# A four-layer scan and attention kernel: a four-tile convolution in the fronts, du turned by transposes, and the second layer's diagonal sets on ScalarE

## The chip, the cores and the metric

The kernel runs on one core of a Trainium2 chip. The metric is the device time of the whole program in microseconds (us), lower is better. TensorE is called PE, VectorE DVE, ScalarE ACT, GpSimd POOL, and SP is the queue that issues the transfers.

## The reference, cut to what matters

The input x is 4 images of 64x64 positions with 128 channels, all float32. Four layers follow one another. Layers 0 and 1 are the ones that the change touches; the change leaves layers 2 and 3 (pairwise attention, linear attention, and two sets of experts) as they are.

```python
# layers 0 and 1, on the group-normed x of each image (L = 4096 positions, 256 inner channels)
xc, z = jnp.split(x @ w_in, 2, axis=-1)
xc = depthwise_conv_3x3(xc, conv_w) + conv_b
u  = silu(xc)
# four scans over the positions: by rows, by columns, and both reversed
# (layer 1 visits the image in windows of 16x16); state h has 16 entries per channel
def step(h, inp):
    h = h * exp(delta * A) + (delta * u)[..., None] * B
    return h, einsum('gdn,gn->gd', h, C)
# B, C and delta come from a projection of u; delta goes through softplus
y = sum of the four scans, put back in image order, + u * D for each
y = layernorm(y) * silu(z)
x = x + y @ w_out
```

## The kernel before

Channels lie on the 128 partitions; `h` is one of the two halves of the 256 inner channels, and a chunk is T = 512 positions (8 image rows), so an image has 8 chunks. For each image and each of the two layers the program runs three stages, with a barrier of all engines between them: a front, a scan stage and a back. After both layers comes the attention of that image, and after all four images the tail (experts and linear attention).

The **front** (`dve_front`, `pe_front`, `act_front`) norms the image, projects it (`xn`, 16 matmuls of 512 columns a front), copies the projection into the padded image `ypad`, convolves, and applies silu into `V`. The half h = 0 is convolved by PE: for each chunk 9 matmuls of 128x128 weights (`diag`: the identity times one tap of the weights) and 512 columns add into PSUM bank 6 or 7. The half h = 1 is convolved by DVE, 4 blocks of 1024 positions with 9 operations each, into `acc`. ACT takes silu of both kinds in the order `turns`. In layer 0 DVE then starts `Y` as `V` times a weight for each channel, 4096 positions for each half. In layer 1 it makes four `skip` matrices. A load of ACT's function table ends the front on ACT.

The **scan stage** has 32 steps (`st`): 4 directions k times 8 chunks. Layer 0 goes round the four directions within a chunk, so that only each fourth step needs a new projection, delta and B (`opens`, `coming`); in layer 1 each step is such a one, and the directions follow one another, 8 steps each. Each step has 16 substeps n, each of which handles a pair of tiles of 128x512. In each substep ACT makes two decays (`decays`, L537), PE spreads the input for the scans with 32 small matmuls of 64x64 tiles (`inputs`, L392, two trace records for each), DVE runs two scans (L613), POOL weighs the result with C (`weigh`, L716), and PE adds it over the states (`ysum`, L414). DVE adds the step's result into `Y` (`keep_y`, L642 or L638) in the next step at n = 3.

The weights of `inputs` are `duT`, the product du = delta * u with positions on partitions. POOL makes du for the next step after its substep 6 (`Pool.inputs`, L694; L683 for the column directions of layer 1). PE turns it ahead of its substep 12 (`turn_du`, called at n = 10, L369), and ACT copies it out of PSUM (L514, n = 11). The moving operand of `inputs` is D, 16 sets of four diagonal blocks of B (`diagonal`). By the table `by_pool`, ACT makes most of the sets with four instructions each (L477), POOL some with one instruction each (L704). In the first step of a stage POOL makes the odd sets; in later steps of layer 1 it makes sets 0 and 15. `built` says at which substep a set is made: set n - 2 of the next step at n of this one, and sets 14 and 15 of the step itself at n = 0 and 1. At n = 0 to 3 ACT also does the softplus work of the next step (`abs_relu`, `exp`, `log`, `square`), POOL adds `small` (L673) after n = 3, and DVE finishes with `softplus_max` and `softplus_add` after n = 6 and 7 (L593, L598).

The order on each engine is the order in which the code above is written; no scheduler moves anything. Buffers bound how far engines run apart: 6 decay tiles (NA), 4 pairs of scan results (NHS), 6 weighed tiles (NGS), and two PSUM buffers for the spread input.

## Time and profile before

| | us |
|---|---|
| median of 3 runs | 18033.1 (18027.1 to 18037.32) |
| the profiled execution | 18027.1, its span 18025.1 |
| PE busy | 15012.2 (83% of the span) |
| ACT busy | 13995.2 (78%) |
| DVE busy | 13619.0 (76%) |
| POOL busy | 10867.5 (60%) |

Busy shares are means over stages of different kinds. The stages of the first image stand one behind the other in the trace: front of layer 0 up to 113.8 us, scan stage up to about 1462, back up to about 1535, front of layer 1 up to 1632.2, scan stage up to about 3087, back up to about 3167, attention up to about 4530. The other three images repeat them, and the tail ends the program. The rows of the trace count two records for each float32 matmul, and one for a transpose.

### The profile page before, as it was taken

How to read it: one execution, taken by the hardware profiler on the slowest of the kernel's cores; microseconds unless marked ns; L12 is line 12 of the kernel's file. 1: busy time of each engine (PE TensorE's matmuls, PEld its weight loads, DVE VectorE, ACT ScalarE, POOL GpSimd, SP SyncE). 2: the span in 40 equal slices, each digit the busy share in tenths (PEclk: the TensorE clock that was granted, in tenths of full speed). 3: DMA queues.
4: the chain of work that ended last, by engine and by line, in shares of the span. 5: the costliest groups of instructions: out<-in, count | busy, mean ns of one | idle time of the engine just before them, and what ended most of it. 6: DMA issues, size and time to landing. Idle time of an engine off the chain costs nothing. (4 is left out here: it accounts for less than half of the span.)

```text
span 18025.1 us, 718816 instructions
## 1 busy us (share of the span) xinstructions
PE 15012.2 (83%) x323012; PEld 8219.5 (46%) x323012; DVE 13619.0 (76%) x14016; ACT 13995.2 (78%) x23911; POOL 10867.5 (60%) x5044
## 2 busy tenths in 40 slices
PE   8888998777898898777888899877798889877777
PEld 4554554333554555333455455433355455533333
DVE  8997998445998899643899799844599889964333
ACT  5775997996775889799577689799677588979933
POOL 7995998002997899300799599800299789930000
PEclk9999999888999999988999999988899999998887
DMA  1221222000221222000122122200022122200033
GB/s 52 62 62 48 75 76 64 1 1 25 62 62 49 68 72 77 25 1 3 54 60 62 49 74 77 63 1 1 25 61 62 50 67 73 78 25 1 5 118 126
DMA packets 489934, 909.32 MB, mean 50 GB/s; under 512 B 87060, under 2 KB 93862, under 8 KB 483256
## 3 DMA queue, kind: packets, MB, share of 16 engines
q1 hardware_dynamic: 486840, 863.21, 16.1%
q8 instruction: 2535, 41.53, 1.0%
q14 instruction: 559, 4.58, 0.1%
HBM read 656.30 MB, written 38.80 MB: 39 GB/s over the span
## 5 line engine op out<-in xcount | busy, mean ns | idle before, releaser
L716 POOL TENSOR_TENSOR arena<-xT,arena 128x1024 f32<-128x1024 f32 x4096 | 9608.0, 2400 | 278.1 <-DVE xT L613 215.1
L613 DVE TENSOR_TENSOR_SCAN xT<-arena,ps 128x512 f32<-128x512 f32 x7168 | 8595.1, 1262 | 342.9 <-issue 230.1
L537 ACT ACTIVATE arena<-arena,na 128x512 f32<-128x512 f32 x8192 | 5707.1, 716 | 1953.9 <-DVE xT L613 1920.8
L392 PEld LDWEIGHTS ps<-arena 64*64 64x64 f32 x262144 | 4352.3, 138 | 3909.0 <-DVE xT L613 2441.2
L392 PE MATMUL ps<-arena 64*64 64x64 f32 x262144 | 4916.2, 225 | 1059.3 <-DVE xT L613 979.3
L414 PE MATMUL ps<-arena,pair 128*64 128x512 f32 x16384 | 4291.0, 624 | 17.4 <-POOL arena L716 17.4
L1281 POOL TENSOR_SCALAR_AFFINE_SELECT arena<-arena 128x128 f32<-128x128 f32 x128 | 49.3, 385 | 4345.3 <-ACT arena L1204 4345.3
L1176 PE MATMUL ps<-arena,w2pick 128*32 128x512 f32 (+3 forms) x13824 | 1811.0, 667 | 932.9 <-ACT arena L1204 785.1
L1219 ACT ACTIVATE arena<-VY,arena 128x2048 f32<-128x2048 f32 (+41 forms) x1536 | 2073.3, 1423 | 110.6 <-PE ps L1176 108.3
L1260 DVE COPY arena<-ps 128x512 f32<-128x512 f32 (+2 forms) x576 | 356.1, 644 | 1836.4 <-PE ps L1152 1836.4
L1176 PEld LDWEIGHTS ps<-arena,w2pick 128*32 128x32 f32 x13824 | 438.8, 125 | 2188.1 <-issue 929.5
L477 ACT ACTIVATE arena<-pair,arena 128x64 f32<-128x64 f32 x5408 | 1416.0, 335 | 0.0
L613 DVE TENSOR_TENSOR_SCAN xT<-arena,zero,ps 128x512 f32<-128x512 f32 x1024 | 1230.4, 1262 | 159.3 <-PE ps L392 94.9
L414 PEld LDWEIGHTS ps<-arena,pair 128*64 128x64 f32 x16384 | 916.2, 137 | 900.3 <-issue 600.7
L673 POOL TENSOR_TENSOR arena<-arena 128x1024 f32<-128x1024 f32 x160 | 383.8, 2399 | 1241.5 <-ACT arena L507 1241.5
L477 ACT ACTIVATE arena<-anti,arena 128x64 f32<-128x64 f32 x3584 | 941.5, 335 | 0.0
L1214 ACT ACTIVATE VY<-VY 128x6144 f32<-128x6144 f32 (+5 forms) x192 | 938.2, 4887 | 0.0
L1214 ACT ACTIVATE arena<-arena 128x6144 f32<-128x6144 f32 (+5 forms) x192 | 938.1, 4886 | 0.0
L1245 DVE TENSOR_SCALAR VY<-VY,arena 128x1536 f32<-128x1536 f32 (+15 forms) x768 | 680.2, 949 | 220.4 <-PE ps L1176 220.4
L1245 DVE TENSOR_SCALAR arena<-VY,arena 128x1536 f32<-128x1536 f32 (+15 forms) x768 | 678.6, 947 | 27.6 <-ACT VY L1194 20.7
L1176 PE MATMUL ps<-VY,w2pick 128*32 128x512 f32 (+3 forms) x4608 | 512.7, 579 | 152.3 <-ACT VY L1214 151.8
L1160 PE MATMUL ps<-VY,arena 128*128 128x129 f32 x4224 | 573.5, 282 | 75.8 <-DVE arena L1260 75.8
(228 smaller groups left out, 12198.4 us busy)
## 6 DMA issues: line engine op xcount, KB each, us to landing
arena<-c_rows_dram SPq DMA_DIRECT2D x4096, 128.0 KB, 2.9
arena<-arena SPq DMA_DIRECT2D x640, 256.0 KB
arena<-in_u_dram SPq DMA_DIRECT2D x64, 1024.0 KB, 7.3
residual_dram<-xT SPq DMA_DIRECT2D x10, 2048.0 KB, 6.7
xT<-residual_dram SPq DMA_DIRECT2D x48, 256.0 KB, 5.5
xT<-in_xT_dram SPq DMA_DIRECT2D x4, 2048.0 KB, 8.0
xT<-in_xT_dram SPq DMA_DIRECT2D x32, 256.0 KB, 5.3
xT<-residual_dram SPq DMA_DIRECT2D x4, 2048.0 KB, 7.9
```

Of the source, the lines that this page charges most:

```text
L392: m = e.matmul(b[HP * x:HP * x + HP, u, at:at + HP], duT[HP * r:HP * r + HP, it % 2, j, g * HP:g * HP + HP], D[HP * r:HP * r + HP, 2 * q + ...
L414: m = e.matmul(ps[HP * u:HP * u + HP, Y0 + h, :], pair[:, :], G[:, 2 * (i % NGS) + u, :], start=(q == 0), stop=(q == NQ - 1))
L477: i = e.activation(D[:, n, x, :], anti[:, :] if st.turn_b else pair[:, :], ACT.Copy, scale=BTs[:, p % 2, NS * x + n:NS * x + n + 1])
L537: e.activation(decay[:, j % NA, :], turned(d) if st.turn_b else d, ACT.Exp, scale=w["na"][:, st.kw, g, q:q + 1]).then_inc(a_ready, 1)
L613: e.tensor_tensor_scan(H[:, 2 * (i % NHS) + h, :], decay[:, j % NA, :], b_pair(i)[:, h, :], first, ALU.mult, ALU.add).then_inc(scan_done, 1)
L673: e.tensor_tensor(du[:, :, :], tmp[:, :, :], du[:, :, :], ALU.subtract).then_inc(w_done, 1)
L716: e.tensor_tensor(G[:, 2 * (i % NGS):2 * (i % NGS) + 2, :], H[:, 2 * (i % NHS):2 * (i % NHS) + 2, :], c.to_broadcast([P, 2, T]), ALU.mult) ...
L1160: o = e.matmul(ps[:, 6, 0:P + 1], scoresT[:, (z % 4) * T + y * P:(z % 4) * T + y * P + P], tok[:, 4 * z + y, :], start=(z == 0 and y == 0) ...
L1176: m = e.matmul(ps[32 * c:32 * c + 32, x, 0:n], w2pick[:, u, :], tanh[u][:, c, x * T:x * T + n], start=(u == 0), stop=(u == 3))
L1214: i = e.activation(t, t, ACT.Tanh)
L1219: i = e.activation(tanh[u][:, c, 0:n], a_g[:, a.off:a.off + n], ACT.Tanh, bias=f_bias[:, f:f + 1])
L1245: e.tensor_scalar(tanh[u][:, c, 0:a.N], a_g[:, a.off:a.off + a.N], f_bias[:, f:f + 1], None, ALU.add).then_inc(summed, 1)
```

## The change

There are three edits.

1. `by_pool` keeps only the first step of a stage: sets 0 and 15 of the later steps of layer 1 go from POOL to ACT.
2. POOL stores du in blocks of 64 positions (`blocks`), so that 128 neighbouring columns hold what the turn puts on partitions. It does so with two instructions of 512 elements a step, or with four of 256 in the column directions of layer 1, where one of 1024 or two of 512 stood. `turn_du` turns it with 8 transposes of 128x128 in place of 16 matmuls of 128x64 weights and 128 columns.
3. In the fronts PE convolves with four 64x64 tiles. A window is now 1024 positions (two chunks) of one half: each tap takes four matmuls of 512 columns, one for each pair of a row half r and a column half x. The chunk x ^ r goes to bank `conv_bank(n) + (x ^ r)`, and its channels come out with the halves swapped where x and r differ, so silu reads that chunk with two instructions of 64 partitions. PE takes five windows (`by_pe`: all four of h = 0, and the last of h = 1), DVE three (`by_dve`). `diag` holds both halves, 18 matrices of 64 columns. In layer 0 ACT starts the second half of `Y[:, 0]`.

```diff
-        diag = region("a", 9 * P).rearrange("p (a t) -> p a t", a=9)
+        diag = region("a", 2 * 9 * HP).rearrange("p (h a t) -> p h a t", h=2, a=9)
...
         def by_pool(ly, p, n):
-            return n % 2 == 1 if p == 0 else ly == 1 and n in (0, 15)
+            return p == 0 and n % 2 == 1
...
+        def blocks(v):
+
+            return v.rearrange("p (j r t) -> p j r t", r=2, j=4)
...
             def turn_du(s, st, prepped):
                 e = s.e
-                e.wait_ge(du_done, st.it + 1)
+                e.wait_ge(du_done, 2 * st.it + 2)
                 e.wait_ge(delta_done, prepped)
                 for j in range(4):
                     for h in range(2):
-                        for r in range(2):
-                            at = 2 * P * r + HP * j
-                            m = e.matmul(ps[HP * r:HP * r + HP, M0 + j // 2, (j % 2) * 2 * P + h * P:(j % 2) * 2 * P + h * P + P],
-                                         du[:, h, at:at + HP], ident[:, :], start=True, stop=True)
+                        m = e.transpose(ps[:, M0 + j // 2, (j % 2) * 2 * P + h * P:(j % 2) * 2 * P + h * P + P],
+                                        du[:, h, j * P:j * P + P], ident[:, :])
                 m.then_inc(dut_ps, 1)
...
-                d, o = delta[:, st.p % 2], du[:, :, :]
-                if ly == 1 and st.k % 2:
-                    for h in range(2):
-                        i = e.tensor_tensor(o[:, h, :].rearrange("p (g w h) -> p g w h", g=2, w=16),
-                                            d[:, h, :].rearrange("p (g w h) -> p g w h", g=2, w=16), order(1, 1, st.nat, h), ALU.mult)
-                else:
-                    u = V[:, :, st.nat * T:st.nat * T + T]
-                    if st.k % 2:
-                        u = V[:, :, :].rearrange("p s (h w) -> p s w h", w=W)[:, :, st.nat * ROWS:st.nat * ROWS + ROWS, :]
-                        d, o = d.rearrange("p s (a b) -> p s a b", a=ROWS), o.rearrange("p s (a b) -> p s a b", a=ROWS)
+                for h in range(2):
+                    u = order(ly, st.k % 2, st.nat, h)
+                    d = delta[:, st.p % 2, h, :]
+                    o = blocks(du[:, h, :])
+                    if len(u.shape) == 4:
+                        for r in range(2):
+                            i = e.tensor_tensor(o[:, :, r, :].rearrange("p j (w h) -> p j w h", w=4),
+                                                d[:, 2 * P * r:2 * P * r + 2 * P].rearrange("p (j w h) -> p j w h", j=4, w=4),
+                                                u[:, r].rearrange("p (j w) h -> p j w h", j=4), ALU.mult)
+                    else:
+                        u = u.rearrange("p (r j t) -> p r j t", r=2, j=4) if len(u.shape) == 2 else u.rearrange("p (r j) t -> p r j t", r=2)
+                        o, d = o.rearrange("p j r t -> p r j t"), d.rearrange("p (r j t) -> p r j t", r=2, j=4)
                         if ly == 0 and st.back:
-                            u = u[:, :, ::-1, ::-1]
-                    elif ly == 0 and st.back:
-                        u = u[:, :, ::-1]
-                    i = e.tensor_tensor(o, d, u, ALU.mult)
-                i.then_inc(du_done, 1)
+                            u = u[:, ::-1, ::-1, ::-1]
+                        i = e.tensor_tensor(o, d, u, ALU.mult)
+                    i.then_inc(du_done, 1)
...
-        CP = 4
-
-        turns = [(0, 0), (1, 0), (0, 1), (1, 1), (0, 2), (0, 3), (1, 2), (0, 4), (1, 3), (0, 5), (0, 6), (0, 7)]
...
-            return of(q, turns.index((h, c)), NCH + CP)
+        by_pe = [(0, 0), (0, 1), (1, 3), (0, 2), (0, 3)]
+        by_dve = [0, 1, 2]
+        NPE, NDVE = len(by_pe), len(by_dve)
+
+        turns = [(0, 0), (1, 0), (0, 1), (1, 1), (1, 3), (0, 2), (1, 2), (0, 3)]
...
+        def silu_of(q, h, p):
+            return of(q, turns.index((h, p)), len(turns))
...
+        def conv_bank(n):
+
+            return (6, 0)[n % 2]
...
-            for tap in range(9):
-                i = e.tensor_scalar(diag[:, tap, :], ident[:, :], w["cw"][:, 0, tap:tap + 1], None, ALU.mult)
+            for h in range(2):
+                for tap in range(9):
+                    i = e.tensor_scalar(diag[:, h, tap, :], pair[:, :], w["cw"][:, h, tap:tap + 1], None, ALU.mult)
             i.then_inc(diag_done, 1)
...
+            e.wait_ge(cvd_done, of(q, 9 * NDVE - 1, 9 * NDVE))
             if ly == 0:
-                for n, h in enumerate((1, 0)):
-                    if h == 0:
-                        e.wait_ge(cv_done, of(q, NCH - 1, NCH))
-                    else:
-                        e.wait_ge(cvd_done, of(q, 9 * CP - 1, 9 * CP))
-                    e.wait_ge(silu_done, silu_of(q, h, (NCH, CP)[h] - 1))
-                    e.tensor_scalar(Y[:, h, :], V[:, h, :], dall[:, h:h + 1], None, ALU.mult).then_inc(yi_done, 1)
+                for h, n in ((1, by_pe.index((1, 3))), (0, NPE - 1)):
+                    e.wait_ge(cv_done, of(q, n, NPE))
+                    e.wait_ge(silu_done, of(q, turns.index((1, 2) if h else (0, 3)), len(turns)))
+                    x = L if h else L // 2
+                    e.tensor_scalar(Y[:, h, 0:x], V[:, h, 0:x], dall[:, h:h + 1], None, ALU.mult)
             else:
-                e.wait_ge(cv_done, of(q, NCH - 1, NCH))
-                e.wait_ge(cvd_done, of(q, 9 * CP - 1, 9 * CP))
+                e.wait_ge(cv_done, of(q, NPE - 1, NPE))
                 for d in range(2):
...
-            for c in range(NCH):
-                e.wait_ge(pad_done, of(q, 2 * min(c + 1, NCH - 1), 2 * NCH))
-                if c >= 2:
-                    e.wait_ge(silu_done, silu_of(q, 0, c - 2))
+            for n, (h, p) in enumerate(by_pe):
+                e.wait_ge(pad_done, of(q, 2 * min(2 * p + 2, NCH - 1) + h, 2 * NCH))
+                if n >= 2:
+                    e.wait_ge(silu_done, silu_of(q, *by_pe[n - 2]))
+                settled(e)
                 for tap in range(9):
-                    a = ROWS * c + tap // 3
-                    m = e.matmul(ps[:, 6 + c % 2, :], diag[:, tap, :], padv[:, 0, a:a + ROWS, tap % 3:tap % 3 + W],
-                                 start=(tap == 0), stop=(tap == 8))
+                    for r in range(2):
+                        for x in range(2):
+                            c = 2 * p + (x ^ r)
+                            a = ROWS * c + tap // 3
+                            m = e.matmul(ps[HP * x:HP * x + HP, conv_bank(n) + (x ^ r), :], diag[HP * r:HP * r + HP, h, tap, :],
+                                         padv[HP * r:HP * r + HP, h, a:a + ROWS, tap % 3:tap % 3 + W], start=(tap == 0), stop=(tap == 8))
                 m.then_inc(cv_done, 1)
...
-            def silu(dst_h, row, rows, src, bias):
+            def silu(h, row, rows, src, bias, chans=slice(0, P)):
 
                 if ly == 0:
-                    e.activation(V[:, dst_h, row * W:(row + rows) * W], src, ACT.Silu, bias=bias).then_inc(silu_done, 1)
+                    return e.activation(V[chans, h, row * W:(row + rows) * W], src, ACT.Silu, bias=bias)
+                hg, wh = row // 16, row % 16
+                v = V[chans, h, hg * 1024:hg * 1024 + 1024].rearrange("p (g a b) -> p a g b", g=4, a=16)
+                return e.activation(v[:, wh:wh + rows], src.rearrange("p (a g b) -> p a g b", a=rows, g=4), ACT.Silu, bias=bias)
+
+            for h, p in turns:
+                if (h, p) in by_pe:
+                    n = by_pe.index((h, p))
+                    e.wait_ge(cv_done, of(q, n, NPE))
+                    silu(h, ROWS * 2 * p, ROWS, ps[:, conv_bank(n), :], w["cb"][:, h:h + 1])
+                    for x in range(2):
+                        to = slice(HP * (1 - x), HP * (1 - x) + HP)
+                        i = silu(h, ROWS * (2 * p + 1), ROWS, ps[HP * x:HP * x + HP, conv_bank(n) + 1, :], w["cb"][to, h:h + 1], to)
+                    i.then_inc(silu_done, 1)
                 else:
-                    hg, wh = row // 16, row % 16
-                    v = V[:, dst_h, hg * 1024:hg * 1024 + 1024].rearrange("p (g a b) -> p a g b", g=4, a=16)
-                    e.activation(v[:, wh:wh + rows], src.rearrange("p (a g b) -> p a g b", a=rows, g=4),
-                                 ACT.Silu, bias=bias).then_inc(silu_done, 1)
-
-            for h, c in turns:
-                if h == 0:
-                    e.wait_ge(cv_done, of(q, c, NCH))
-                    silu(0, ROWS * c, ROWS, ps[:, 6 + c % 2, :], w["cb"][:, 0:1])
-                else:
-                    e.wait_ge(cvd_done, of(q, 9 * c + 8, 9 * CP))
-                    silu(1, 16 * c, 16, acc[:, c % 2, :], 0.0)
+                    n = by_dve.index(p)
+                    e.wait_ge(cvd_done, of(q, 9 * n + 8, 9 * NDVE))
+                    silu(1, 16 * p, 16, acc[:, n % 2, :], 0.0).then_inc(silu_done, 1)
+            if ly == 0:
+                e.wait_ge(silu_done, of(q, len(turns) - 1, len(turns)))
+                e.activation(Y[:, 0, L // 2:L], V[:, 0, L // 2:L], ACT.Copy, scale=dall[:, 0:1])
```

On PE, the convolution in the front of layer 0 (VY holds the padded image, arena `diag`), before:

```order
42 L883 MATMUL ps<-VY,arena 128x512 x18
43 L880 ISA
44 L883 MATMUL ps<-VY,arena 128x512 x9
45 L880 REGISTER_ALU
46 L883 MATMUL ps<-VY,arena 128x512 x9
```

and now, with the start of the scan stage behind it:

```order
42 L892 MATMUL ps<-VY,arena 64x512 x72
43 L883 REGISTER_ALU
44 L892 MATMUL ps<-VY,arena 64x512 x36
45 L883 REGISTER_ALU
46 L892 MATMUL ps<-VY,arena 64x512 x36
47 L883 REGISTER_ALU
48 L892 MATMUL ps<-VY,arena 64x512 x36
49 L258 ISA
```

Eight chunks of 9 matmuls (the last four stand behind the first rows) have become five windows of 36.

On ACT in a step of layer 1, from `abs_relu` (L489, L490; now L491) to `square` (L507; now L508), before:

```order
1400 L490 ACTIVATE arena<-ps 128x1024
1401 L477 ACTIVATE arena<-pair,arena 128x64 x4
1402 L537 ACTIVATE arena<-arena,na 128x512 x2
1403 L495 ACTIVATE arena<-arena 128x1024
1404 L537 ACTIVATE arena<-arena,na 128x512 x2
1405 L469 ACTIVATE arena<-ps 128x64
1406 L501 ACTIVATE ps<-arena 128x1024
1407 L537 ACTIVATE arena<-arena,na 128x512 x2
1408 L507 ACTIVATE arena<-arena 128x1024
```

and now:

```order
1448 L491 ACTIVATE arena<-ps 128x1024
1449 L478 ACTIVATE arena<-pair,arena 128x64 x4
1450 L538 ACTIVATE arena<-arena,na 128x512 x2
1451 L496 ACTIVATE arena<-arena 128x1024
1452 L478 ACTIVATE arena<-pair,arena 128x64 x4
1453 L538 ACTIVATE arena<-arena,na 128x512 x2
1454 L470 ACTIVATE arena<-ps 128x64
1455 L502 ACTIVATE ps<-arena 128x1024
1456 L478 ACTIVATE arena<-pair,arena 128x64 x4
1457 L538 ACTIVATE arena<-arena,na 128x512 x2
1458 L508 ACTIVATE arena<-arena 128x1024
```

Two more sets of four stand between `exp` and `square`, one ahead of `log` and one behind it.

On POOL in the same steps, before:

```order
125 L704 TENSOR_TENSOR arena<-pair,arena 128x256
126 L716 TENSOR_TENSOR arena<-xT,arena 128x1024
127 L704 TENSOR_TENSOR arena<-pair,arena 128x256
128 L716 TENSOR_TENSOR arena<-xT,arena 128x1024
129 L673 TENSOR_TENSOR arena<-arena 128x1024
130 L716 TENSOR_TENSOR arena<-xT,arena 128x1024 x3
131 L694 TENSOR_TENSOR arena<-arena,VY 128x1024
```

and now:

```order
122 L717 TENSOR_TENSOR arena<-xT,arena 128x1024 x13
123 L674 TENSOR_TENSOR arena<-arena 128x1024
124 L717 TENSOR_TENSOR arena<-xT,arena 128x1024 x3
125 L695 TENSOR_TENSOR arena<-arena,VY 128x2x4x64 x2
```

The two sets (L704) have gone from POOL, and du is made by two instructions.

## Rows read from the trace of the kernel before

**Rows 1.** Busy time per stretch: layer 1 by direction (k 0 to 3), then layer 0.

```profile
core 0: us, PE busy (x) PEld busy (x) DVE busy (x) ACT busy (x) POOL busy (x), PEclk, DMA share, GB/s
1713.79:2015.53 301.74, 281.19 (x8107) 168.75 (x8100) 292.60 (x294) 280.85 (x673) 301.74 (x142) 1.00 0.28 78
2106.48:2384.67 278.19, 257.58 (x6949) 147.63 (x6942) 259.80 (x252) 243.73 (x577) 263.64 (x126) 0.98 0.26 72
2429.23:2686.34 257.11, 229.73 (x6928) 140.78 (x6920) 251.05 (x258) 240.30 (x577) 257.11 (x119) 1.00 0.28 78
2773.47:3047.91 274.44, 242.66 (x6933) 146.29 (x6924) 259.32 (x258) 240.56 (x572) 264.37 (x129) 0.95 0.26 73
187.29:1425.75 1238.46, 1112.39 (x33835) 683.65 (x33824) 1202.13 (x1006) 879.56 (x1916) 1215.62 (x519) 0.97 0.21 61
```

**Rows 2.** Timeline of the front of layer 0: start, length, engine, line [idle before].

```profile
29.91 1.85 DVE L825 TENSOR_SCALAR arena<-ident,cw 128x128 f32<-128x128 f32 x9
...
48.55 61.97 PE L883 MATMUL ps<-VY,arena 128*128 128x512 f32 x144
...
91.07 1.06 ACT L904 ACTIVATE VY<-arena 128x1024 f32<-128x1024 f32 x1 [3.00 <-DVE arena L846]
...
110.56 0.69 ACT L904 ACTIVATE VY<-ps,cb 128x512 f32<-128x512 f32 x1 [7.04 <-PE ps L883]
111.26 1.28 ACT L1854 ACT_TABLE_LOAD   x1
111.28 2.35 DVE L855 TENSOR_SCALAR VY<-VY,dall 128x4096 f32<-128x4096 f32 x1 [16.76 <-ACT VY L904]
113.82 1.06 PE L340 MATMUL ps<-VY,wx 128*41 128x256 f32 x8 [3.30 <-DVEq L258]
```

**Rows 3.** Timeline of the end of layer 1's front and the first turn behind it.

```profile
1630.10 0.69 ACT L908 ACTIVATE VY<-ps,cb 128x512 f32<-128x512 f32 x1 [7.04 <-PE ps L883]
...
1632.27 1.06 PE L340 MATMUL ps<-VY,wx 128*41 128x256 f32 x8 [2.21 <-ACTq L258]
...
1649.00 3.27 PE L369 MATMUL ps<-ident,arena 128*64 128x128 f32 x32 [10.67 <-POOL arena L694]
```

**Rows 4.** PE and DVE around a turn and substep in layer 1, column direction.

```profile
2316.57 1.97 PE L369 MATMUL ps<-ident,arena 128*64 128x128 f32 x32
2318.47 1.16 PE L392 MATMUL ps<-arena 64*64 64x64 f32 x64
...
2319.56 1.94 PE L414 MATMUL ps<-arena,pair 128*64 128x512 f32 x8
2319.75 1.28 DVE L613 TENSOR_TENSOR_SCAN xT<-arena,ps 128x512 f32<-128x512 f32 x1 [0.53 <-issue]
```

**Rows 5.** Timeline of PE in the attention: eight transposes of 128x128.

```profile
3298.02 1.09 PE L1152 MATMUL ps<-ident,arena 128*128 128x128 f32 x8
```

**Rows 6.** Groups by line in layer 1, direction 0 (seven steps): busy, mean ns.

```profile
L477 ACT ACTIVATE arena<-pair,arena 128x64 f32<-128x64 f32 x392 | 103.0, 335 | 0.0
...
L704 POOL TENSOR_TENSOR arena<-pair,arena 128x256 f32<-128x256 f32 x14 | 10.2, 728 | 0.0
```

**Rows 7.** Who waited for whom, layer 1, direction 1: total us, times, longest.

```profile
DVE xT L613 <- issue: 13.4, 31, 0.7
```

**Rows 8.** The same in layer 1, direction 0.

```profile
ACT arena L537 <- DVE xT L613: 15.6, 34, 0.6
```

**Rows 9.** Timeline of POOL making du: row and column direction.

```profile
1858.31 2.50 POOL L694 TENSOR_TENSOR arena<-arena,VY 128x1024 f32<-128x1024 f32 x1
...
2308.45 3.01 POOL L683 TENSOR_TENSOR arena<-arena,VY 128x512 f32<-128x512 f32 x2 [0.40 <-DVE arena L598]
```

**Rows 10.** PE and DVE in direction 3 after an idle time, then that stretch.

```profile
2867.73 1.99 PE L392 MATMUL ps<-arena 64*64 64x64 f32 x64 [2.90 <-DVE xT L613]
...
2873.66 1.28 DVE L613 TENSOR_TENSOR_SCAN xT<-arena,ps 128x512 f32<-128x512 f32 x1 [1.23 <-ACT arena L537]
...
2867.73:2875.40 7.67, 7.67 (x140) 4.46 (x140) 6.44 (x8) 6.66 (x18) 7.65 (x4) 0.61 0.11 36
```

13 lines of the change are left out of this document (5 added, 8 removed).

## The prediction

> **What bounds the kernel now.** I read the stages first, then each engine's busy time within a stage, then the timeline where an engine waits. In the scan stages the four engines are all close to full, so the shares of the whole program say little. In layer 1 the directions differ [rows 1]. Direction 0: seven steps in 301.74 us, 43.1 us a step; POOL is busy for all of it, DVE for 292.60 (1.3 us idle a step), ACT for 280.85 (3.0 us idle a step). Direction 2: 257.11 / 6 = 42.9 us a step, POOL again without a gap. Directions 1 and 3: 278.19 / 6 = 46.4 and 274.44 / 6 = 45.7 us a step; POOL has 2.4 and 1.7 us idle a step, ACT 5.7, and DVE has 3.1 and 2.5. There DVE with its waits sets the pace. In layer 0 a step takes 1238.46 / 30 = 41.3 us, with 0.8 us idle on POOL and 1.2 us on DVE.
>
> The waits on DVE named "issue" [rows 7] are waits for PE: after the turn (1.97 us) PE makes the next spread input from 2318.47 for 1.16 us, to 2319.63, and DVE, 0.53 us idle, starts at 2319.75 [rows 4]. PE works in order, so each thing that it does besides `inputs` and `ysum` late in a step pushes on DVE.
>
> The fronts are simpler. The convolution on PE runs from 48.55 for 61.97 us without a gap, and silu, the start of `Y` and the barrier hang on its end; DVE's share is done by 91.07 [rows 2]. In layer 1 the last silu starts at 1630.10, and the scan stage at 1632.27 [rows 3]. So PE bounds the fronts alone.
>
> **The fronts, edit 3.** Removed: 144 records in 61.97 us, 0.430 us each [rows 2]. Added: 5 windows x 36 matmuls = 360 records of the same 512 columns. Nothing in the trace shows 512 columns on four 64x64 tiles. The nearest rows: `ysum`, two tiles side by side, takes 8 records in 1.94 us, whose last one needs some 0.2 us to drain, so 0.43 us for each two; `inputs`, four 64x64 tiles, takes 64 records of 64 columns in 1.16 us [rows 4], less the same 0.2 is 0.015 us each, where 64 of 512 columns of a lone record would be 0.054. That is 3.6 at a time. With four at a time the convolution takes 360 / 4 x 0.430 = 38.7 us, with 3.6 it takes 43.0. I take 38.7, since what a small matmul pays once weighs less over 512 columns. Gain 23.3 us.
>
> What is lost around it: DVE makes 18 weight matrices of 64 columns in place of 9 of 128 (1.85 us [rows 2]), and the projection waits behind it; by elements it costs nothing more, by count 1.85 more; I take 1.25, as small operations are mostly fixed cost. Behind the last window stand three silus in place of one. The old one is 0.69 us; the three overlap a little, 1.9 together, +1.2. In layer 0 ACT then copies 2048 elements for `Y`: a 1024-element silu takes 1.06 [rows 2], so 1.9 us; its table load (1.28) comes after that, where before it lay beside DVE's 2.35. Before: from the last silu to DVE's end 111.28 + 2.35 - 110.56 = 3.1 us; now 1.9 + 1.9 + 1.3 = 5.1, +2.0 for layer 0. Layer 1 pays the +1.2. DVE's three blocks end some 11 us before its four did and PE's last window starts after them, so DVE is not next; PE never waits for silu, which has a window of 7.7 us for its 1.9. Net: 23.3 - 1.25 - 2.0 = 20.0 us for layer 0, 23.3 - 1.25 - 1.2 = 20.8 for layer 1, times 4 images = **163 us**.
>
> **The turn, edit 2.** Before: 32 records in 1.97 us [rows 4]; after: 8 transposes in 1.09 us, as in the attention [rows 5]. PE gains 0.88 us in each of 256 steps. At a stage's start the turn is on the path and slow (3.27 us [rows 3]); 8 transposes at double their 1.09 would save 1.1, at 1.09 they save 2.2; I take 1.5, times 8 stages = **12 us**. Within the steps the gain counts only where DVE waits for PE. Directions 1 and 3 have most of that: 13.4 us in six steps of direction 1 [rows 7], 2.2 a step. I take 0.8 us a step there and 0.6 in direction 3. Bounds: nothing, and 1.7 where the backlog behind the turn goes as well. In layer 0 POOL has only 0.8 us a step to give; I take 0.3 of it, bounds 0 and 0.7, times 32 steps x 4 = **38 us**.
>
> POOL pays for the blocks: 2 x 512 elements instead of 1024, which took 2.50 us; the 2 x 512 of the column directions took 3.01 [rows 9], with the same count of elements read in another order. I take no change, since a set of 256 elements (0.73 us [rows 6]) against 1024 in 2.50 shows little fixed cost. If each instruction added 0.1, the four of directions 1 and 3 would cost 0.2 a step where POOL has idle time; if the blocks cost as much as the columns do, 0.5 a step in the row directions would eat that gain.
>
> **The diagonal sets, edit 1.** POOL loses two sets a step: 10.2 us for 14 [rows 6], 1.46 at most, 1.2 without the overlap. Its need in direction 0 falls from 43.1 to 41.9. DVE needs 41.8 and its waits. ACT gains two sets of four: 103.0 us for 98 sets is 1.05 each [rows 6], 1.9 to 2.1 a step. Its busy time goes from 40.1 to 42.1, and its waits for PE (some 0.5) remain. So in directions 0 and 2 ACT is next, at about 42.5, with all three engines within 2%. I take 0.4 us a step off direction 0 and 0.5 off direction 2; bounds 0 and 0.8. Does ACT come late within a step? The sets stand between `exp` and `square`. ACT waits for DVE to free decay tiles in 34 places in seven steps of direction 0 [rows 8]: it has all six tiles in store then, some 7 us of scans, and a delay of 1.9 is made up before DVE feels it. In directions 1 and 3 ACT has 5.7 us idle a step, which hide both sets. `square` itself comes 1.9 us later, and POOL's `small` waits for it; POOL runs several us behind there. Layer 1 in all: (0.4 + 0.8 + 0.5 + 0.6) x 8 steps x 4 images = **74 us**.
>
> **Sum.** 163 + 12 + 38 + 74 = 287 us off the profiled execution's 18027.1 gives 17740; the median of the runs shown is 6 us above it, so 17746.
>
> **Rivals.**
> (a) The fronts pay and the scan stages do not: what POOL gives, ACT takes, and the turn's 0.88 us is lost in PE's waits for DVE. For it: three engines within 2% of each other. Against: DVE's waits after the turn are plain in the rows. Time: 18033 - 163 - 12 = 17858.
> (b) The four tiles run two at a time, since the row halves r = 0 and r = 1 of one window write the same bank, though other partitions of it. `inputs` does not show this: its row halves write different banks. Then 360 / 2 x 0.430 = 77.4 us, 38.7 more than forecast in each of 8 fronts: 17746 + 310 = 18056. The Trainium skill, in TensorEngine Tiling (Array Packing), Restrictions and Gotchas, says that different row tiles cannot access the same PSUM bank at the same time; this is that rule. The Trainium skill's page PSUM — Partial Sum Buffer, on PSUM bank collisions, reads the conflict by bank and group of partitions, and the edit keeps those apart; no run here shows either.
> (c) Slower: transposes leave PE looking idle, and its clock falls in every step behind the turn. The place where the clock falls now: after 2.90 us of idle time `inputs` took 1.99 us in place of 1.16, the granted clock was 0.61 of 2.4 GHz over 7.67 us, and DVE lost 1.23 us [rows 10]. Behind a turn stand also the projection and delta's matmuls, so DVE would lose 1.2 to 3.8 us a step, say 2.5, x 256 = 640: 18033 - 175 + 640 = 18498. It decides from 0.7 us a step (175 / 256). Against it: a turn is 1.1 us between bursts of other matmuls, and in the attention eight transposes ran in 1.09 [rows 5]. The rule stands in the Trainium skill, TensorE: Matmul & The Clock Gate, PE-mode transpose: transposes do not count as busy in the same way.
> (d) ACT is late after all, and its 1.9 us fall on DVE in the 128 steps of layer 1: 243 us lost, with the fronts and 38 of layer 0 kept: 18033 - 213 + 243 = 18063.
>
> **Chances.** Forecast 0.62, (a) 0.20, (b) 0.06, (c) 0.04, (d) 0.05, something else slower 0.03. The forecast's own range is 17620 (0.7 a step in layer 0 or 1.1 in layer 1, and cheap weight matrices) to 17850. The 8 in 10 range reaches over (a) with the convolution at 3.6 tiles (8 x 4.3 = 34 us): 17620 to 17892. A measurement can tell 0.2%, 36 us. (b) and (d) lie within that of no change, mostly: faster 0.83, same 0.09, slower 0.08.
>
> **What would show it.** The convolution in one front: 38.7 us and 360 records, or 77. The front's end 20 us earlier. The turn: 8 records in 1.1 us, DVE's wait behind it gone. POOL with gaps in directions 0 and 2, ACT nearly without. Wrong if `inputs` behind a turn takes 1.99 in place of 1.16, if POOL's du costs over 3 us in the row directions, or if DVE's waits for decays grow.

## The result, and the profile after

The changed kernel takes 17733.32 us (median of 3 runs, 17724.99 to 17744.2) where the kernel before takes 18033.1. The ratio is 0.9835, 95% interval 0.9812 to 0.9857, so it is faster by 300 us. The forecast was 17746. The profiled execution has a span of 17731.4 us, against 18025.1 before. Line numbers have moved: the convolution L883 is now L892, `turn_du` L369 is L370, `inputs` L392 is L393, `ysum` L414 is L415, du L694 and L683 are L695 and L687, the scan L613 is L614.

The front of layer 0, as a timeline (start, length, engine, line, tiles, count, and the idle time before it with what ended it):

```profile
29.86 3.01 DVE L832 TENSOR_SCALAR arena<-pair,cw 128x64 f32<-128x64 f32 x18
...
49.68 38.86 PE L892 MATMUL ps<-VY,arena 64*64 64x512 f32 x360
...
88.61 2.08 ACT L913 ACTIVATE VY<-ps,cb 128x512 f32<-128x512 f32 x3 [4.71 <-PE ps L892]
90.72 2.00 ACT L933 ACTIVATE VY<-VY,dall 128x2048 f32<-128x2048 f32 x1
90.72 1.28 DVE L861 TENSOR_SCALAR VY<-VY,dall 128x2048 f32<-128x2048 f32 x1 [4.42 <-ACT VY L913]
92.73 1.28 ACT L1870 ACT_TABLE_LOAD   x1
...
94.19 1.94 PE L343 MATMUL ps<-VY,wx 128*41 128x256 f32 x8 [5.65 <-ACTq L257]
```

The 360 records take 38.86 us, 0.108 each, where a record of 128x128 took 0.430 [rows 2]: all four tiles run together. The scan stage starts at 94.19, where it started at 113.82 [rows 2], 19.6 us earlier. The new tail is plain: three silus, ACT's copy for `Y`, the table load. The last row matters later: the projection follows 5.65 us of idle PE and takes 1.94 us, where it followed 3.30 and took 1.06.

The same start of the scan stage in layer 1, timeline of PE, then the granted clock of both stretches (columns as in [rows 1], PEclk as a share of full speed):

```profile
1577.77 1.94 PE L343 MATMUL ps<-VY,wx 128*41 128x256 f32 x8 [3.63 <-ACTq L257]
1580.27 2.08 PE L360 MATMUL ps<-arena,wdt 9*128 9x256 f32 x8 [0.56 <-ACT arena L465]
1596.23 1.97 PE L370 MATMUL ps<-ident,arena 128*128 128x128 f32 x8 [10.80 <-POOL arena L695]
1599.31 1.98 PE L393 MATMUL ps<-arena 64*64 64x64 f32 x64 [1.11 <-ACT arena L515]
```

```profile
1577.77:1582.35 4.58, 4.01 (x16) 1.85 (x16) 0.00 (x0) 0.47 (x1) 0.00 (x0) 0.50 0.03 7
1596.23:1601.29 5.06, 3.95 (x74) 3.43 (x76) 0.00 (x0) 1.53 (x2) 3.42 (x6) 0.50 0.92 215
```

A granted clock of 0.50 is the lower level, 1.2 GHz. That projection is not the rule, though: in the other three images it ran at full clock in layer 1, and before the change two of the four fronts of layer 0 already had a slow one. Image 1 (the second) of layer 1 in the changed kernel, then image 1 of layer 0 in the kernel before:

```profile
5778.34 1.07 PE L343 MATMUL ps<-VY,wx 128*41 128x256 f32 x8 [3.62 <-ACTq L257]
```

```profile
4390.38 1.94 PE L340 MATMUL ps<-VY,wx 128*41 128x256 f32 x8 [3.30 <-DVEq L258]
```

A turn within the steps (first row), and an `inputs` and a `ysum` behind it, on PE in layer 1, direction 1:

```profile
2255.01 1.09 PE L370 MATMUL ps<-ident,arena 128*128 128x128 f32 x8
2256.03 1.16 PE L393 MATMUL ps<-arena 64*64 64x64 f32 x64
2257.12 1.94 PE L415 MATMUL ps<-arena,pair 128*64 128x512 f32 x8
```

The turn takes 1.09 us for 1.97 [rows 4], and what follows it takes 1.16 us, as before, at a granted clock of 1.00.

The windows of [rows 1], in the same order: layer 1 by direction, then layer 0.

```profile
1660.37:1957.51 297.14, 275.51 (x7939) 162.86 (x7932) 291.45 (x294) 290.62 (x729) 295.37 (x136) 1.00 0.28 79
2048.79:2321.18 272.39, 253.00 (x6808) 142.60 (x6801) 258.62 (x251) 251.12 (x625) 257.56 (x125) 0.97 0.27 74
2365.03:2621.56 256.53, 225.84 (x6784) 137.09 (x6776) 250.58 (x259) 248.97 (x625) 253.10 (x115) 0.99 0.29 78
2706.80:2973.72 266.92, 233.05 (x6789) 138.44 (x6780) 258.27 (x259) 249.21 (x621) 256.59 (x127) 0.97 0.27 75
168.17:1386.32 1218.15, 1084.59 (x33114) 653.47 (x33104) 1198.64 (x1005) 877.90 (x1916) 1215.55 (x548) 0.97 0.21 62
```

In the first image direction 0 falls from 301.74 to 297.14 us, direction 1 from 278.19 to 272.39, direction 2 from 257.11 to 256.53, direction 3 from 274.44 to 266.92, and layer 0 from 1238.46 to 1218.15. In layer 0 POOL is now busy for 1215.55 of 1218.15 us: the little idle time that it had is used up. ACT has gone from 280.85 to 290.62 in direction 0, so DVE, ACT and POOL stand within 5 us of each other there.

**Where the 294 us of the profiled spans went.** I added the stages of all four images from DVE's rows (one profiled execution of each kernel): a front runs from its group-norm aggregate to the first addition into `Y`, a scan stage over its next 30 steps.

| sum over four images, us | before | after | gain | forecast |
|---|---|---|---|---|
| 8 fronts with first steps | 1312.0 | 1157.8 | 154.2 | 175 |
| layer 0, 30 steps each | 4944.9 | 4877.3 | 67.6 | 38 |
| layer 1, 30 steps each | 5334.6 | 5256.1 | 78.5 | 74 |
| last steps | 285.8 | 286.7 | -0.9 | 0 |
| all else: backs, attention, tail (difference to the span) | | | -5.7 | 0 |

Per step of layer 1 the gains are 0.60 us in direction 0, 1.44 in direction 1, 0.18 in direction 2 and 0.44 in direction 3; in layer 0 it is 0.56.

### The profile page after: what moved, and what is told of

The parts are those of the page before. It is cut to its first block and busy times, and to the rows that moved or that the text cites. A ratio compares the mean times of both kernels' runs of the same rounds, so it can differ in the third digit from the quotient of the medians.

```text
span 17731.4 us, 711039 instructions
## 1 busy us (share of the span) xinstructions
PE 14626.1 (82%) x318596; PEld 7897.5 (45%) x318596; DVE 13506.3 (76%) x14016; ACT 14197.2 (80%) x24955; POOL 10759.6 (61%) x5116
## 3 DMA queue, kind: packets, MB, share of 16 engines
q1 hardware_dynamic: 486840, 863.21, 16.5%
## 5 line engine op out<-in xcount | busy, mean ns | idle before, releaser
L614 DVE TENSOR_TENSOR_SCAN xT<-arena,ps 128x512 f32<-128x512 f32 x7168 | 8570.1, 1259 | 237.5 <-issue 163.1
L393 PEld LDWEIGHTS ps<-arena 64*64 64x64 f32 x262144 | 4360.0, 138 | 3977.7 <-DVE xT L614 2461.0
L393 PE MATMUL ps<-arena 64*64 64x64 f32 x262144 | 4929.2, 225 | 1119.6 <-DVE xT L614 1045.7
L415 PE MATMUL ps<-arena,pair 128*64 128x512 f32 x16384 | 4290.3, 623 | 19.9 <-POOL arena L717 17.4
L478 ACT ACTIVATE arena<-pair,arena 128x64 f32<-128x64 f32 x5888 | 1543.3, 335 | 0.0
L614 DVE TENSOR_TENSOR_SCAN xT<-arena,zero,ps 128x512 f32<-128x512 f32 x1024 | 1226.6, 1260 | 146.0 <-ACT arena L538 81.2
L415 PEld LDWEIGHTS ps<-arena,pair 128*64 128x64 f32 x16384 | 917.2, 137 | 908.0 <-issue 607.1
L478 ACT ACTIVATE arena<-anti,arena 128x64 f32<-128x64 f32 x4096 | 1077.0, 335 | 0.0
```

The lines of the kernel that those rows point to most:

```text
L393: m = e.matmul(b[HP * x:HP * x + HP, u, at:at + HP], duT[HP * r:HP * r + HP, it % 2, j, g * HP:g * HP + HP], D[HP * r:HP * r + HP, 2 * q + ...
L415: m = e.matmul(ps[HP * u:HP * u + HP, Y0 + h, :], pair[:, :], G[:, 2 * (i % NGS) + u, :], start=(q == 0), stop=(q == NQ - 1))
L478: i = e.activation(D[:, n, x, :], anti[:, :] if st.turn_b else pair[:, :], ACT.Copy, scale=BTs[:, p % 2, NS * x + n:NS * x + n + 1])
L614: e.tensor_tensor_scan(H[:, 2 * (i % NHS) + h, :], decay[:, j % NA, :], b_pair(i)[:, h, :], first, ALU.mult, ALU.add).then_inc(scan_done, 1)
```

## Experiments: each edit alone and in pairs

The first question is whether the three edits pay what the sum says of each. Six kernels give all combinations.

**e1_front**: the kernel before with edit 3 alone (from the diff above all but `by_pool`, `blocks`, du and `turn_du`).

> The kernel before with the new fronts alone (four tiles, five windows on PE, three blocks on DVE); turn and diagonal sets as before. If the three edits simply add up, this saves what the trace of the changed kernel shows at the fronts, 19.6 us in layer 0 and some 20 in layer 1, so about 158 us: 17875 us. If an earlier front also changed the scan stages behind it (another phase of the clock, say), it would be off that by more than 10 us.

**e2_turn**: edit 2 alone (`blocks`, du and `turn_du`).

> The kernel before with du by blocks and the eight transposes alone. Theory A, the turn's shorter time counts wherever DVE waits for PE: layer 0 gives the 18 us a stage that the changed kernel shows (73 us), directions 1 and 3 of layer 1 about 1.1 us a step (70 us), and POOL's dearer du takes some 10 back in directions 0 and 2: 133 us less, 17900 us. Theory B, the layer 1 gain comes from the diagonal sets: only the 73 us of layer 0, 17960 us.

**e3_sets**: edit 1 alone.

```diff
-            return n % 2 == 1 if p == 0 else ly == 1 and n in (0, 15)
+            return p == 0 and n % 2 == 1
```

> The kernel before with the sets 0 and 15 of layer 1 on ScalarE alone. As forecast: 0.45 us a step in directions 0 and 2, nothing in 1 and 3, 30 us less, 18003 us. Theory B (the sets carry layer 1): 70 us less, 17963 us. Theory C (ACT comes late to DVE): slower, up to 18100 us.

**e4_no_sets**: the changed kernel with that line undone.

```diff
-            return p == 0 and n % 2 == 1
+            return n % 2 == 1 if p == 0 else ly == 1 and n in (0, 15)
```

> The changed kernel with sets 0 and 15 back on POOL, so fronts and turn without the sets. Theory A: the sets are worth little beside the turn, 17742 us, within 15 us of the changed kernel. Theory B: 17800 us.

**e10_front_sets** and **e11_turn_sets**: edits 3 and 1, and edits 2 and 1.

> The kernel before with edit 3 (fronts) and edit 1 (diagonal sets on ScalarE), du still whole and turned by 16 matmuls. Theory A, the edits add up as they do alone: 18033 - 126 - 15 = 17892. Theory B, the sets are worth twice as much once the fronts are the new ones, since the new fronts alone left layer 1 some 30 us slower than before and the sets take that back: 17905 - 31 = 17875, with layer 1 at about 5330 us over the four images in place of 5365. Theory C, the sets pay only beside the transposes, where PE is no longer what DVE waits for: 17900 or more.

> The kernel before with edits 1 and 2 (diagonal sets and the turn), fronts as before. Theory A, the edits add up as alone: 18033 - 112 - 15 = 17906. Theory C, the sets pay beside the transposes, 31 in place of 15: 17888. If both this one and the one with fronts and sets come out as the sum of their single edits, what the three together gain beyond their sum is a matter of all three, and stays open.

Measured, each against the median of the kernel before on the same chip:

| edits | us | ratio, 95% interval | gain, us |
|---|---|---|---|
| fronts (e1_front) | 17905.6 | 0.9929, 0.9912 to 0.9945 | 126 |
| turn (e2_turn) | 17919.19 | 0.9936, 0.9919 to 0.9952 | 112 |
| sets (e3_sets) | 18016.57 | 0.9995, 0.9986 to 1.0005 | 15 |
| fronts, turn (e4_no_sets) | 17764.36 | 0.9851, 0.9835 to 0.9868 | 267 |
| fronts, sets (e10_front_sets) | 17908.0 | 0.9935, 0.9918 to 0.9952 | 119 |
| turn, sets (e11_turn_sets) | 17860.62 | 0.9910, 0.9893 to 0.9926 | 166 |
| all three | 17733.32 | 0.9835, 0.9812 to 0.9857 | 300 |

e2_turn lies nearer to its theory A, with the full price of the turn. e4_no_sets lies between its theories, 22 us from A and 36 from B, and outside the 15 us that A allowed. e3_sets gives half of the 30 us expected, and its interval includes no gain at all. e1_front misses 17875 by 31 us (below). The single gains sum to 253, and the three together give 300. In pairs, turn and sets give 166 where their single gains sum to 127, fronts and turn 267 for 238, fronts and sets 119 for 141. The intervals are 17 to 41 us wide to each side, so each of these differences is a median's word; only that between e2_turn and e11_turn_sets rests on runs that stand well apart (17906.9 to 17922.36 and 17856.49 to 17872.33). The sets gain 15 alone and -7 beside the fronts, but 54 beside the turn and 33 beside turn and fronts. So by the medians the sets pay only where the transposes are, which is theory C of the last two runs; e11_turn_sets came out another 27 us below its figure. The traces show how. Direction 0 of layer 1, seven steps, for the kernel before (a wait only), the sets alone, the turn alone, and both; behind each window the waits (total us, times, longest):

```profile
DVE xT L613 <- issue: 4.9, 16, 0.6
```

e3_sets, sets alone:

```profile
1712.84:2014.14 301.30, 281.59 (x8108) 169.12 (x8101) 292.70 (x294) 291.54 (x729) 294.85 (x128) 1.00 0.27 78
```

```profile
DVE xT L613 <- issue: 7.4, 23, 0.6
POOL arena L716 <- DVE xT L613: 5.9, 9, 1.1
```

e2_turn, turn alone:

```profile
1691.28:1993.38 302.10, 277.35 (x7940) 162.99 (x7933) 292.75 (x294) 279.37 (x672) 302.10 (x150) 1.00 0.27 77
```

```profile
DVE ps L595 <- POOL arena L675: 3.5, 5, 1.0
DVE xT L615 <- PE ps L394: 3.4, 11, 0.5
DVE xT L615 <- issue: 1.5, 4, 0.5
```

e11_turn_sets, both:

```profile
1698.52:1993.78 295.26, 275.82 (x7940) 163.12 (x7932) 291.37 (x294) 290.08 (x729) 295.03 (x135) 1.00 0.27 79
```

```profile
DVE xT L615 <- issue: 3.1, 10, 0.5
POOL arena L718 <- DVE xT L615: 0.2, 1, 0.2
```

Before, POOL was busy for all of the 301.74 us [rows 1], and DVE waited for PE for 7.7 us (4.9 as "issue" and 2.8 that the trace names). With the sets taken off POOL, POOL waits for DVE (5.9 us), DVE still waits for PE for 7.4 us, and the window is 301.30: the second bound is as near as the first. With the turn alone DVE waits for PE for 4.9 us (3.4 and 1.5), but POOL has no gap in 302.10 us, and DVE waits for it too (3.5). With both, DVE waits for PE for 3.7 us, and only then does the window fall, to 295.26, by 0.9 us a step. Over four images the sets beside the turn take layer 1's steps from 5294.9 us (e2_turn) to 5237.5 (e11_turn_sets): direction 0 from 43.23 to 42.24 us a step, direction 2 from 42.85 to 42.22, directions 1 and 3 by 0.03 each. Without the turn they take 5334.6 to 5325.6. (Sums of single executions are good to some 10 to 20 us.) With the new fronts direction 0 tells the same: 43.34 to 43.21 us a step without the transposes (e1_front, e10_front_sets), 43.24 to 42.54 with them (e4_no_sets, the changed kernel). Direction 2 does not: there the sets give 0.24 without and 0.26 with.

Layer 0's gain is the turn's alone: 4944.9 before, 4870.2 in e2_turn, 4943.2 in e3_sets, 4954.2 in e1_front.

**What stays open** is the fronts' effect on the scan stages. In e1_front the fronts save 150.6 us (1312.0 to 1161.4), but layer 0's steps are 9.3 us longer than before and layer 1's 30.7, and so the time falls by 126 only. Adding the fronts costs the scan steps 40 us alone, 10 beside the sets, -1 beside the turn, and 25 beside both, each from one execution. Those of e1_front and e10_front_sets were not typical: 12 us above the median and 40 below it. By the medians, what the fronts' own saving loses elsewhere is about 25, 47, -2 and 19 us: much where the turn is by the old matmuls, little beside the transposes alone. No instruction of these stages differs. One thing goes with it: in 80 executions of the two kernels and the experiments, all but the last, one with a mean granted clock 0.001 higher than the others of its kernel is 8.6 us shorter (correlation -0.74). e10_front_sets shows it best: 17868.39 at 0.934, and 17905.94 to 17915.04 at 0.930 to 0.932. The kernel before averages 0.9334, e1_front 0.9320. Part of that difference is arithmetic (conv time at full clock is gone), so by the slope it explains less than 12 of the 40 us. No run here separates the rest from chance.

## Experiments: what makes the turn pay

Edit 2 has two halves: du in blocks, and transposes for matmuls.

**e5_blocks_old_turn**: the changed kernel, its turn made by 16 matmuls of 128x64 weights as before, on the blocks.

```diff
-                        m = e.transpose(ps[:, M0 + j // 2, (j % 2) * 2 * P + h * P:(j % 2) * 2 * P + h * P + P],
-                                        du[:, h, j * P:j * P + P], ident[:, :])
+                        for r in range(2):
+                            at = P * j + HP * r
+                            m = e.matmul(ps[HP * r:HP * r + HP, M0 + j // 2, (j % 2) * 2 * P + h * P:(j % 2) * 2 * P + h * P + P],
+                                         du[:, h, at:at + HP], ident[:, :], start=True, stop=True)
```

> The changed kernel, its turn by the 16 matmuls of 64 weight columns as before, read from the block layout: POOL pays for the blocks and PE gains nothing. Theory A: PE's turn goes back from 1.1 to 1.97 us; 150 us more than the changed kernel, 17883 us, and POOL's share of it can be read against the fronts-alone kernel. If the turn's length does not matter and only what surrounds it does, it stays within 30 us of 17733.

**e6_full_matmul_turn**: `e.matmul` with `ident` as the moving operand in place of `e.transpose`, same eight tiles.

> The changed kernel, its turn by 8 matmuls of 128x128 against the identity instead of 8 transposes: two records each, 16 in all. If the number of columns that stream through decides, a turn takes 16 x 0.107 = 1.7 us and some 0.2 to drain, and the time is that of the 16 small matmuls, 17883 us. If the count of instructions is what costs (PE waits on issue around a turn), it lies half way, 17800 us. If transposes cost clock in the steps, the granted clock here is above the changed kernel's 0.932 by 0.005 or more.

e5_blocks_old_turn took 17883.76 (0.9920, 0.9904 to 0.9937), as expected; e6_full_matmul_turn 17861.63 (0.9904, 0.9887 to 0.9921), 21 below the 17883 that a turn without gain would give and far from 17800. A turn in each, timelines of PE, e5_blocks_old_turn first:

```profile
1653.93 1.97 PE L372 MATMUL ps<-ident,arena 128*64 128x128 f32 x32
```

```profile
1654.48 2.05 PE L370 MATMUL ps<-ident,arena 128*128 128x128 f32 x16
```

Eight matmuls of 128x128 take as long as sixteen of half the width; eight transposes, which are one record each and not two, take 1.09. The blocks alone bring nothing that can be told (e5_blocks_old_turn against e10_front_sets, 24 us, where the latter's runs lie 47 us apart), and the transposes are worth 17883.76 - 17733.32 = 150 us beside the other edits (144 where each is taken against the kernel before on its own chip). Layer 0 gives its whole gain back without them (4955.1 and 4947.0 us). POOL pays for the blocks. Groups in layer 0, before and after, then in direction 1, before and after (busy us, mean ns):

```profile
L694 POOL TENSOR_TENSOR arena<-arena,VY 128x1024 f32<-128x1024 f32 x30 | 79.2, 2640 | 0.0
```

```profile
L695 POOL TENSOR_TENSOR arena<-arena,VY 128x512 f32<-128x512 f32 x60 | 84.1, 1438 | 0.0
```

```profile
L683 POOL TENSOR_TENSOR arena<-arena,VY 128x512 f32<-128x512 f32 x10 | 15.1, 1526 | 1.2 <-DVE arena L598 1.1
```

```profile
L687 POOL TENSOR_TENSOR arena<-arena,VY 128x256 f32<-128x256 f32 x20 | 16.5, 858 | 0.9 <-DVE arena L599 0.8
```

By busy time du costs 84.1 - 79.2 = 4.9 us more in 30 steps of layer 0, 0.16 a step, and 16.5 - 15.1 = 1.4 us more in five steps of a column direction, 0.28 a step.

e6_full_matmul_turn also tests rival (c): its mean granted clock, with matmuls in every turn, is 0.932, and that of the changed kernel, with transposes, is 0.932 too. The Trainium skill, TensorE: Matmul & The Clock Gate, PE-mode transpose, holds that transposes do not count as busy in the same way; in bursts of 1.1 us between other matmuls that is worth nothing that these runs show. (Behind the first turn of a stage, which follows 10.8 us of idle PE, it is another matter; see the first turn below.)

## Experiments: tuning what the change left

**e7_one_set_back**: set 15 goes back to POOL in directions 0 and 2.

```diff
-            return p == 0 and n % 2 == 1
+            return n % 2 == 1 if p == 0 else ly == 1 and (p // NCH) % 2 == 0 and n == 15
```

> The changed kernel with one set (15) back on POOL in directions 0 and 2 of layer 1, where ACT was busy for 97% to 98% of the time. If ACT is what bounds them, it gives 1.0 us a step and POOL takes 0.6: 0.3 us less a step in 64 steps, 20 us, 17713 us. If POOL and DVE bound them as much, no change, 17733 us.

It took 17729.3 (0.9829, 0.9813 to 0.9846), 4 us less than the changed kernel and inside its spread. With engines this level it does not matter which of them makes that set.

**e8_front_tidy**: the changed kernel; the 18 weight matrices are made three at a time between chunks 1 to 6 of `xn`, and in layer 0 DVE starts all of `Y`, three quarters of h = 0 ahead of the last silu, so that ACT's copy goes.

```diff
-            for h in range(2):
-                for tap in range(9):
-                    i = e.tensor_scalar(diag[:, h, tap, :], pair[:, :], w["cw"][:, h, tap:tap + 1], None, ALU.mult)
...
+                for a in range(3 * (c - 1), 3 * c) if 1 <= c <= 6 else ():
+                    h, tap = a // 9, a % 9
+                    i = e.tensor_scalar(diag[:, h, tap, :], pair[:, :], w["cw"][:, h, tap:tap + 1], None, ALU.mult)
...
-                e.activation(Y[:, 0, L // 2:L], V[:, 0, L // 2:L], ACT.Copy, scale=dall[:, 0:1])
```

> The changed kernel with two things moved in the fronts. The 18 weight matrices are made three at a time between the normed chunks, where DVE waits 1.17 us for PE each time; that takes 3.0 us off the path of each front if they fit there. In layer 0 DVE starts Y for the first three quarters of half 0 ahead of the last window's silu, and ACT has no part in it: 2.0 us less. Expected: 8 x 3.0 + 4 x 2.0 = 32 us less, 17701 us. If PE's projection is delayed by the matrices between, half of that.

It took 17702.29 (0.9813, 0.9796 to 0.9829), 31 us less than the changed kernel, as expected (338 less than the kernel before on its chip). The fronts' sum falls from 1157.8 to 1124.1. The front of layer 0:

```profile
46.50 38.86 PE L892 MATMUL ps<-VY,arena 64*64 64x512 f32 x360
...
87.52 1.28 ACT L1867 ACT_TABLE_LOAD   x1
87.54 0.75 DVE L861 TENSOR_SCALAR VY<-VY,dall 128x1024 f32<-128x1024 f32 x1 [3.64 <-ACT VY L913]
88.98 1.52 PE L343 MATMUL ps<-VY,wx 128*41 128x256 f32 x8 [3.62 <-ACTq L257]
```

The convolution starts 3.18 us earlier (49.68 to 46.50), since the matrices had stood ahead of the projection, and its end is 2.03 us nearer to the scan stage (idle 5.65 to 3.62).

**e9_tidy_and_set**: both of these.

> The changed kernel with the tidied front (weight matrices made three at a time between the norm's chunks, the start of Y in DVE's order, 29 to 31 us less there) and with set 15 back on POOL in directions 0 and 2 (4 us less, inside its interval). If the two add up: 17733 - 31 - 4 = 17698. If the 4 us were only chance: 17702. Over 17715 would say that the two stand in each other's way.

It took 17695.7 (0.9819, 0.9802 to 0.9835), 331 us less than the kernel before on its chip. That cannot be told from e8_front_tidy: the two do not stand in each other's way, and whether the set's 4 us are real stays open.

**e12_clock_held**: e9_tidy_and_set with matmuls that nobody reads behind each front's last window.

```diff
+            flat = diag.rearrange("p h a t -> p (h a t)")
+            for n in range(7):
+                for r in range(2):
+                    for x in range(2):
+                        e.matmul(ps[HP * x:HP * x + HP, 2 + (x ^ r), :], diag[HP * r:HP * r + HP, 0, n, :],
+                                 flat[HP * r:HP * r + HP, 0:T], start=True, stop=True)
```

> The kernel with the tidied front and set 15 back on POOL (17696), with 28 matmuls more on PE behind each front's last window (seven of the same groups of four 64x64 tiles, 512 columns, 3.0 us; nobody reads what they give). They fill the 3.6 us in which PE is idle there. Theory A, the idle time behind the shorter convolution is why the first matmuls of the scan stage run at the lower clock: the projection then takes 1.06 us as before the change, in place of 1.94 in layer 1, delta's matmuls 1.4 to 1.85 in place of 2.08, and a front gains 1 to 2.5 us: 17696 - 8 x 1.7 = 17682, low end 17676. Theory B, the clock there does not hang on that idle time: the rows stay at 1.94 and 2.08, time 17696. Slower, above 17705: the added work is waited for, or moves the clock the wrong way.

It took 17711.99 (0.9822, 0.9809 to 0.9836), 16 us more than e9_tidy_and_set. PE at the end of layer 1's front and at the first `inputs`, e12_clock_held, with the granted clock of the projection and delta's matmuls behind it:

```profile
1568.63 6.19 PE L899 MATMUL ps<-arena 64*64 64x512 f32 x56
...
1575.19 1.06 PE L343 MATMUL ps<-VY,wx 128*41 128x256 f32 x8 [0.37 <-PEq L257]
...
1576.82 1.13 PE L360 MATMUL ps<-arena,wdt 9*128 9x256 f32 x8 [0.56 <-ACT arena L465]
...
1594.59 1.98 PE L393 MATMUL ps<-arena 64*64 64x64 f32 x64 [1.11 <-ACT arena L515]
```

```profile
1575.19:1577.95 2.76, 2.19 (x16) 1.15 (x16) 0.00 (x0) 0.47 (x1) 0.00 (x0) 1.00 0.02 6
```

Two things happened. The cause is shown for two rows: with PE kept busy the clock there is 1.00, and in all eight stages the projection takes 1.06 or 1.07 us and delta's matmuls 1.13. In e9_tidy_and_set the projection took 1.06 to 1.94, 1.6 in the mean, and delta's matmuls 2.08 each time. From projection to first `inputs` the eight stages take 157.2 us in place of 169.4. And I sized the filling wrong: 28 matmuls are 56 records, 6.19 us and not 3.0, so that the eight fronts take 520.9 us up to their projections in place of 498.6, 2.8 more each. In all, fronts with first steps went from 1122.5 to 1134.9, 12 of the 16 us. Half as many matmuls would fit into the idle time and by these sums give some 12 us; that was not run. The turn 15 us later and the first `inputs` behind it (1.98 us) are at the lower clock either way, behind 10.8 us of idle PE.

## Why the prediction was right, step by step

The time was forecast at 17746 and is 17733. The forecast case holds: the fronts pay, the scan stages pay too. Not every term had its size, and that the total came within 13 us is partly luck: 21 us too many for the fronts with their first steps, and 7 that the rest lost, stand against 30 too few for layer 0 and 4 for layer 1.

- **The convolution**: 38.7 us and 360 records forecast, 38.86 and 360 measured. Rival (b), tiles two at a time, falls. The Trainium skill, in TensorEngine Tiling (Array Packing), Restrictions and Gotchas, says that different row tiles cannot access the same PSUM bank at the same time. That does not hold for row halves that write different partitions of the bank: here they do just that, and four records pass in the 0.430 us of one.
- **Around it**: the weight matrices cost 3.01 - 1.85 = 1.16 us (1.25 forecast). The tail, from the end of the convolution to the projection, grew from 3.30 to 5.65 us in layer 0, 2.35 (2.0 forecast), and from 2.21 to 3.63 in layer 1, 1.42 (1.2).
- **The first turn**: it fell from 3.27 to 1.97 us, and from 3.68 to 1.97 in layer 0 (1.5 forecast, 1.6 in the mean of the eight stages). But fronts and first steps together gave 154 in place of 175. The sum splits at the first record of the projection and at the first `inputs`:

| sum over eight stages, us | before | after | gain | forecast |
|---|---|---|---|---|
| front, up to the projection | 689.8 | 530.7 | 159.1 | 163 |
| projection to first `inputs` | 175.6 | 169.7 | 5.9 | 12 |
| first `inputs` to first addition into `Y` | 446.6 | 457.4 | -10.8 | 0 |

  The fronts themselves had nearly their size. In the second row the clock took back half of what the turn gave: behind the longer tail the projection lost 0.9 us in three of the eight stages, and delta's matmuls 0.7 to 0.9 in each stage of layer 1 and 0.2 in one of layer 0, 5.9 us in all. The sum had costed the tail as time of ACT and DVE alone, and not what PE's idle time does to PE's next work; e12_clock_held shows that cause. The third row had been put at nothing, and its loss goes with the transposes and not with the tail: this stretch takes 454.1 to 457.4 us in the eight kernels that turn du by transposes and 444.5 to 450.5 in the six that turn it by matmuls. Behind the first turn `inputs` took 1.16 us in three of the four stages of layer 1 before, and 1.98 or 1.99 in all 32 stages of layer 1 of those eight kernels, also where the projection ahead of it ran at full clock, as in e2_turn. The kernel before first, then e2_turn (projection, first turn, first `inputs`):

```profile
1653.40 1.16 PE L392 MATMUL ps<-arena 64*64 64x64 f32 x64 [1.13 <-ACT arena L514]
```

```profile
1609.81 1.06 PE L344 MATMUL ps<-VY,wx 128*41 128x256 f32 x8 [2.21 <-ACTq L258]
...
1626.65 1.97 PE L371 MATMUL ps<-ident,arena 128*128 128x128 f32 x8 [10.80 <-POOL arena L696]
...
1629.73 1.98 PE L394 MATMUL ps<-arena 64*64 64x64 f32 x64 [1.11 <-ACT arena L516]
```

  Whether the clock stays low there because the work is transposes, or because it is shorter (1.97 us for 3.27 and more), no run separates: e6_full_matmul_turn has 1.98 too, but behind a projection at the lower clock each time.
- **Layer 0**: 0.3 us a step forecast, 0.56 measured. This term was mis-sized: I had halved what POOL could give. POOL gave all of it (1215.55 busy of 1218.15). du's blocks cost it 0.16 a step, yet its busy time stayed at 1215.6: its `weigh` instructions were busy for 1123.5 us in place of 1127.1.
- **Layer 1**: 74 us forecast, 78.5 measured, by wrong shares. Direction 1 gave 1.44 a step and not 0.8, near the bound of 1.7 which the backlog behind the turn had given: DVE's waits for PE fell from 13.4 [rows 7] to 8.2 us in the first image, where the window gave 0.97 a step; the other images gave more. Direction 2 gave 0.18 and not 0.5, where turn and sets without the new fronts gave 0.68 (42.90 to 42.22, e11_turn_sets); that difference is part of what stays open. Directions 0 (0.60 for 0.4) and 3 (0.44 for 0.6) were near.
- **The sets**: the step named POOL as the bound in directions 0 and 2 and ACT as next. Half of it is right: POOL has gaps now. What it missed is that PE's turn stood as near as POOL there, as DVE's waits in direction 0 show, so the sets alone are worth 15 us and beside the turn up to 54. That the two edits belong together was nowhere in the sum, which added them one by one.
- **ACT late, rival (d)**: it does not show in the time. ACT's waits for DVE in direction 0 fell from 15.6 us [rows 8] to 3.9, so its lead has become small, while DVE's waits for ACT stayed at 0.9 in both; in direction 1 these went from 4.8 to 5.5 us in six steps. Direction 0 of the changed kernel:

```profile
ACT arena L538 <- DVE xT L614: 3.9, 11, 0.6
...
DVE xT L614 <- ACT arena L538: 0.9, 1, 0.9
```

- **Rival (a)**, nothing from the scan stages (17858), falls with e2_turn and e4_no_sets. **Rival (c)** falls within the steps, with the 1.16 us of `inputs` behind a turn and with e6_full_matmul_turn. Its sign, `inputs` at 1.99 us behind a turn, does appear behind the first turn of a stage, once in 32 steps, where it costs some 10 us in all and not 640.
- **POOL's blocks**: costed at nothing. By busy time they cost 0.16 us a step in layer 0, where one instruction was added, 0.28 in the column directions, where two were, and 0.05 in direction 0 (15.1 against 14.8 us in six steps). That is 0.05 to 0.16 for each added instruction, where the bound had been 0.1. The 0.5 for the row directions was too much.

## What to carry to other kernels

Where relief of one engine only lets the next one set the pace, cost the edits in pairs: a relief of one engine alone was worth 15 us, and beside a relief of the other 54. A matmul that only turns data among other matmuls should be a transpose, which is one record in place of two for float32; and a convolution by diagonal weights with 64-channel halves can use all four 64x64 tiles at full rate (0.108 us a record of 512 columns). Time that PE spends idle ahead of a stage can be paid twice, once as waiting and once as slow matmuls behind it (here up to 0.88 us on the projection and 0.95 on delta's matmuls). And read such a row in every image: the first alone would have told another story.
